# Attention row maxima in pairs of PSUM banks, and the heads written out without a loop

**Profile.** How to read it: one execution, slowest core, us unless ns; L and a number is a source line. 1 busy time by engine, 2 the same in 40 slices (tenths; PEclk the granted TensorE clock), 3 DMA queues, 4 the chain that set the end, 5 groups by cost and what they waited for, 6 DMA issues and landing times. The chain is left out here.

```text
span 1912.5 us, 27152 instructions
## 1 busy us (share of the span) xinstructions
PE 1573.6 (82%) x7649; PEld 872.8 (46%) x7650; DVE 1070.7 (56%) x2240; ACT 779.0 (41%) x1498; POOL 182.5 (10%) x248
## 2 busy tenths in 40 slices
PE   6464999969997999993499999999999998666880
PEld 3132344348785666662254444444443434544550
DVE  2565988663111222225398888787988862632334
ACT  3021777722111121110207777676776775221110
POOL 3520000000300000003000000000000000061106
PEclk9786999977998999997759999999999999688995
DMA  7935311111103888872623112111211100424114
GB/s 241 368 122 160 89 47 42 26 46 67 44 1 118 321 301 301 288 281 74 185 68 90 41 23 44 24 23 24 40 27 24 23 2 1 112 80 132 41 50 132
DMA packets 108698, 197.19 MB, mean 103 GB/s; under 512 B 8958, under 2 KB 80371, under 8 KB 108567
## 3 DMA queue, kind: packets, MB, share of 16 engines
q1 hardware_dynamic: 101633, 180.71, 30.3%
q0 software_dynamic: 4608, 12.59, 2.0%
q10 hardware_dynamic: 2326, 2.31, 0.4%
HBM read 144.69 MB, written 50.36 MB: 102 GB/s over the span
## 5 line engine op out<-in xcount | busy, mean ns | idle before, releaser
L910 DVE TENSOR_REDUCE attend_piece_max<-attend_p_bank 128x1 f32<-128x400 f32 (+3 forms) x1280 | 672.5, 590 | 108.6 <-PE attend_p_bank L798 100.1
L890 ACT ACTIVATE attend_probs<-attend_s_bank 128x512 f32<-128x512 f32 (+1 forms) x1088 | 564.6, 602 | 285.5 <-PE attend_s_bank L809 285.4
L798 PE MATMUL attend_p_bank<-attend_k_st,attend_q_st 62*128 62x400 f32 (+2 forms) x1280 | 409.1, 415 | 56.3 <-DMA attend_k_st<-ones_rows 51.2
L809 PE MATMUL attend_s_bank<-attend_q_st,attend_k_st 64*128 64x512 f32 (+1 forms) x1088 | 384.9, 461 | 35.1 <-ACT attend_probs L890 13.1
L809 PEld LDWEIGHTS attend_s_bank<-attend_q_st,attend_k_st 64*128 64x128 f32 (+1 forms) x1088 | 170.4, 185 | 359.2 <-ACT attend_probs L890 337.1
L826 PE MATMUL attend_o_bank<-attend_probs,attend_v_st 128*32 128x512 f32 (+1 forms) x2176 | 294.5, 614 | 1.4 <-ACT attend_probs L890 1.4
L798 PEld LDWEIGHTS attend_p_bank<-attend_k_st,attend_q_st 62*128 62x128 f32 x1280 | 221.1, 197 | 102.1 <-issue 52.9
L1551 DVE TENSOR_TENSOR slots_hid<-slots_b_bank,slots_g_act 128x512 f32<-128x512 f32 x46 | 31.8, 692 | 160.9 <-PE slots_b_bank L1445 160.9
L1521 ACT ACTIVATE slots_g_act<-slots_a_bank 128x512 f32<-128x512 f32 x46 | 27.5, 597 | 170.8 <-PE slots_a_bank L1445 170.8
L1330 DVE TENSOR_TENSOR share_hid<-share_b_bank,share_g_act 128x512 f32<-128x512 f32 (+1 forms) x40 | 27.5, 691 | 119.9 <-PE share_b_bank L1181 93.9
L1445 PE MATMUL slots_a_bank<-slots_w_up,slots_x_t 128*128 128x512 f32 x184 | 88.4, 603 | 6.4 <-DMA slots_w_up<-in_L_ffn_W_dram 6.4
(11 more groups left out here) (223 smaller groups left out, 1513.4 us busy)
## 6 DMA issues: line engine op xcount, KB each, us to landing
slots_w_up<-in_L_ffn_W_dram SPq DMA_DIRECT2D x46, 1024.0 KB, 6.9
slots_w_dn<-in_L_ffn_W_dram SPq DMA_DIRECT2D x23, 1024.0 KB, 7.1
ctx_raw<-in_mask_BxSxS_ik_dram SPq DMA_DIRECT2D x16, 800.5 KB, 8.3
q_rows<-q_part SPq DMA_DIRECT2D x24, 512.0 KB, 4.3
attend_q_st<-q_rows SPq DMA_DIRECT2D x64, 192.0 KB, 4.5
k_rows<-ctx_k_part SPq DMA_DIRECT2D x12, 800.5 KB, 10.5
attend_k_st<-k_rows SPq DMA_DIRECT2D x32, 300.2 KB, 5.9
sorted<-keep_zeros SPq DMA_DIRECT2D x6, 1024.0 KB, 8.7
```

The costliest lines, as they stand in the source:

```text
L798: last = pe.matmul(bank[:, 0:even(kn)], q_st[rows, slot, t * P:(t + 1) * P].bitcast(F32R), k_st[rows, slot, k0:k0 + even(kn)].bitcast(F32R ...
L809: last = pe.matmul(out, k_st[rows, hs, kt * P:kt * P + kn].bitcast(F32R), q_st[rows, hs, q0:q0 + CH].bitcast(F32R), start=True, stop=not m ...
L890: act.activation(probs[0:kn, (kt + hs) % RING, q0:q0 + CH], s_bank[(NC * kt + c + hs) % RING][0:kn, :], ACT.Exp).then_inc(exp_done, 1)
L910: dve.tensor_reduce(dst, bank_of(i, n)[:, 0:kn], AX.X, ALU.max).then_inc(entry_done, 1)
```

**Timings so far.**

| | before |
|---|---|
| median of three executions | 1938.29 us |
| profiled execution, its own time | 1914.41 us |
| its span in the trace | 1912.5 us |
| PE / DVE / ACT busy over the span | 82% / 56% / 41% |
| maxima reductions on DVE (L910) | x1280, 672.5 us busy |
| maxima matmuls on PE (L798) | x1280, 409.1 us busy |
| layer-1 attention, 1050 to 1100 us (heads written out) | PE 48.27, DVE 45.04, ACT 37.19 us busy, granted clock 1.00 |
| layer-1 attention, 1200 to 1250 us (holds a loop back edge) | PE 45.38, DVE 40.29, ACT 33.14 us busy, granted clock 0.93 |
| layer-0 attention, 280 to 300 us | PE 19.36, DVE 17.88, ACT 14.08 us busy, granted clock 1.00 |
| distance of heads in layer 1, written out | 37.15 to 37.32 us |
| distance of heads in layer 1, in the loop | 37.32 to 37.35 us; 42.57, 42.15 and 41.54 us across the three back edges |
| distance of heads in layer 0 | 12.5 us |

**Task.**

```python
def xattn(l, query, context, mask=None):            # for each layer l
    q, k, v = heads(query @ wq + bq), heads(context @ wk + bk), heads(context @ wv + bv)
    scores = einsum('bhqd,bhkd->bhqk', q, k) / sqrt(16)
    if mask is not None:
        scores = where(mask == 0, -inf, scores)
    p = softmax(scores, axis=-1)
    return einsum('bhqk,bhkd->bhqd', p, v) @ wo + bo

x = x + tanh(g_xattn[0]) * xattn(0, layernorm(x), ctx, mask)
x = x + tanh(g_ffn[0])   * experts_0(layernorm(x))
x = x + tanh(g_xattn[1]) * xattn(1, layernorm(x), ctx)
x = x + tanh(g_ffn[1])   * experts_1(layernorm(x))
```

**Change tried.** Four banks become two pairs. A maxima entry is now the lower and the upper query tile of the same number: two matmuls, one into each bank of a pair, and one DVE instruction that reduces both (128 x 2 x 400 to 128 x 2). In a step TensorE's order becomes scores 0 and 1, a pair, scores 2, a pair, the values matmuls, scores 3, the rest (one pair or none in layer 1, none in layer 0). The transposes of the maxima and of the sums take a pair's two places, as they took two banks before. The loop over heads is kept only for the branch with a full mask, which these inputs don't take; in both layers all heads are written out, on every engine.

```diff
--- before.py
+++ after.py
@@ -380,7 +380,8 @@
 class Keys:
 
 
-    def __init__(self, first, size, pieces, late, maxima_at):
+    def __init__(self, first, size, pieces, late, maxima_at, looped=False):
+        self.looped = looped
         self.first, self.S, self.pieces = first, size, pieces
         self.KT = -(-size // P)
         self.late = late
@@ -610,7 +611,7 @@
         o_sb = sc.sb("o_sb", [P, CH], F32)
         inv_sum = sc.sb("inv_sum", [P, RING, NC, NC], F32)
         s_bank = [sc.ps(f"s_bank{n}", [P, CH], F32) for n in range(RING)]
-        p_bank = [sc.ps(f"p_bank{n}", [P, CH], F32) for n in range(BANKS)]
+        p_pair = [sc.ps(f"p_pair{n}", [P, 2, CH], F32) for n in range(BANKS // 2)]
         o_bank = sc.ps("o_bank", [P, CH], F32)
 
         first_in, stack_in = sc.sem("first_in"), sc.sem("stack_in")
@@ -635,7 +636,7 @@
 
         LOADS = 4
         PER = QT * NP
-        cuts = [PER * s // KT for s in range(KT + 1)]
+        cuts = [PER // 2 * s // KT for s in range(KT + 1)]
         ENTRIES = PER + 4
         assert ENTRIES % BANKS == 0 and (NC * KT) % RING == 1
 
@@ -650,13 +651,9 @@
                 now += ["sums"] * (s == keys.sums_at and tail)
                 steps.append([])
                 for what in now:
-                    n += places(what)
+                    n += 2
                     steps[-1].append((what, n - 1))
             return steps, n
-
-        def places(what):
-
-            return 2 if isinstance(what, str) else 1
 
         def entries_before(i):
 
@@ -667,14 +664,9 @@
         def number_of(entry, *heads):
             return next(n for step in entries(*heads)[0] for what, n in step if what == entry)
 
-        def tile_of(what):
-
-            pair, side = divmod(what, 2)
-            t, c = divmod(pair, NP)
-            return side * (QT // 2) + t, c
-
         def bank_of(i, n):
-            return p_bank[((entries_before(i) if isinstance(i, int) else -6) + n) % BANKS]
+
+            return p_pair[((entries_before(i) if isinstance(i, int) else -6) + n) // 2 % (BANKS // 2)]
 
         def chunk_of(c):
 
@@ -684,11 +676,12 @@
 
             def once(i):
                 body(i, i % RING, i < H, i >= 2, 1 <= i <= H)
-            for i in range(4):
+            for i in range(4 if keys.looped else H):
                 once(i)
-            with eng.Fori(4, H - RING + 1, RING) as j:
-                for u in range(RING):
-                    body(j + u, (4 + u) % RING, True, True, True)
+            if keys.looped:
+                with eng.Fori(4, H - RING + 1, RING) as j:
+                    for u in range(RING):
+                        body(j + u, (4 + u) % RING, True, True, True)
             for i in range(H, H + 2):
                 once(i)
 
@@ -749,10 +742,11 @@
                 for t, n in clears[2 * i - 2:2 * i]:
                     sp.dma_start(scratch["sorted"][l][t * P:(t + n) * P, :].rearrange("(t p) d -> p t d", p=P),
                                  const["zeros"][:, :].unsqueeze(1).to_broadcast([P, n, D])).then_inc(cleared, 16)
-            with sp.Fori(4, H - RING, RING) as j:
-                for u in range(RING):
-                    body(j + u, (4 + u) % RING, True, True, True)
-            for i in range(H - RING, H + 1):
+            if keys.looped:
+                with sp.Fori(4, H - RING, RING) as j:
+                    for u in range(RING):
+                        body(j + u, (4 + u) % RING, True, True, True)
+            for i in range(H - RING if keys.looped else 4, H + 1):
                 body(i, i % RING, True, True, True)
             sp.wait_ge(cleared, 16 * len(clears))
 
@@ -784,20 +778,22 @@
                 bank = bank_of(i, n)
                 if what == "maxima":
                     wait(pe, max_ready, i)
-                    last = pe.transpose(bank[0:QT, 0:P], row_max[:, (slot - 1) % RING, :], const["ident"][:, :])
+                    pe.transpose(bank[0:QT, 0, 0:P], row_max[:, (slot - 1) % RING, :], const["ident"][:, :])\
+                        .then_inc(entry_ready, 2)
                 elif what == "sums":
                     wait(pe, o_copied, i - 1)
                     for b in range(NC):
-                        last = pe.transpose(bank[:, b * P:(b + 1) * P], o_sb[:, b * P:(b + 1) * P],
+                        last = pe.transpose(bank[:, 0, b * P:(b + 1) * P], o_sb[:, b * P:(b + 1) * P],
                                             const["ident"][:, :])
+                    last.then_inc(entry_ready, 2)
                 else:
-                    t, c = tile_of(what)
+                    t, c = divmod(what, NP)
                     k0, kn = PIECES[c]
-                    a, t = divmod(t, QT // 2)
-                    rows = slice(a * SIDE, a * SIDE + ROWS)
-                    last = pe.matmul(bank[:, 0:even(kn)], q_st[rows, slot, t * P:(t + 1) * P].bitcast(F32R),
-                                     k_st[rows, slot, k0:k0 + even(kn)].bitcast(F32R), start=True, stop=True)
-                last.then_inc(entry_ready, places(what))
+                    for a in range(2):
+                        rows = slice(a * SIDE, a * SIDE + ROWS)
+                        pe.matmul(bank[:, a, 0:even(kn)], q_st[rows, slot, t * P:(t + 1) * P].bitcast(F32R),
+                                  k_st[rows, slot, k0:k0 + even(kn)].bitcast(F32R), start=True, stop=True)\
+                            .then_inc(entry_ready, 1)
 
             def scores(h, hs, kt, c):
                 kn, q0 = keys_of(kt), chunk_of(c)
@@ -839,7 +835,7 @@
                     now, before = score_step(i, slot, s, tail, fresh), pv_step(i, slot, s, tail, fresh)
                     if now and now[2] == 0:
                         wait(pe, max_in, i * (16 * PART))
-                    for chunks, first, end in (((0, 1), 0, 2), ((2,), 2, 3), ((3,), 3, None)):
+                    for chunks, first, end in (((0, 1), 0, 1), ((2,), 1, 2), ((3,), 2, None)):
                         if chunks == (3,) and before:
                             times_values(*before)
                         for c in chunks if now else ():
@@ -898,36 +894,38 @@
                 dve.memset(k_st[:, n], 0.0).then_inc(k_zero, 1)
 
             def piece(i, slot, what, n):
-                t, c = tile_of(what)
+                t, c = divmod(what, NP)
                 k0, kn = PIECES[c]
-                dst = piece_max[:, slot, t, c:c + 1]
                 wait(dve, entry_ready, entries_before(i) + (n + 1), apart=masked)
                 if masked:
-                    dve.tensor_tensor_reduce(junk[:, n % BANKS, 0:kn], bank_of(i, n)[:, 0:kn],
-                                             mask[:, t, k0:k0 + kn], 1.0, -3.0e38, ALU.add, ALU.max, dst)\
-                        .then_inc(entry_done, 1)
+                    for a in range(2):
+                        tile = a * (QT // 2) + t
+                        dve.tensor_tensor_reduce(junk[:, (n - 1 + a) % BANKS, 0:kn], bank_of(i, n)[:, a, 0:kn],
+                                                 mask[:, tile, k0:k0 + kn], 1.0, -3.0e38, ALU.add, ALU.max,
+                                                 piece_max[:, slot, tile, c:c + 1]).then_inc(entry_done, 1)
                 else:
-                    dve.tensor_reduce(dst, bank_of(i, n)[:, 0:kn], AX.X, ALU.max).then_inc(entry_done, 1)
+                    dve.tensor_reduce(piece_max[:, slot, t:t + QT // 2 + 1:QT // 2, c], bank_of(i, n)[:, :, 0:kn], AX.X,
+                                      ALU.max).then_inc(entry_done, 2)
 
             def split_max(i, n):
 
                 wait(dve, entry_ready, entries_before(i) + (n + 1))
-                turned = bank_of(i, n)[0:QT, 0:P]
+                turned = bank_of(i, n)[0:QT, 0, 0:P]
                 dve.tensor_scalar(m_part[:, 0].bitcast(F32R), turned, -1.0, None, ALU.mult).then_inc(max_high, 1)
                 wait(dve, max_high, i)
                 dve.scalar_tensor_tensor(out=m_part[:, 1].bitcast(F32R), in0=turned, scalar=-1.0,
                                          in1=m_part[:, 0], op0=ALU.mult, op1=ALU.subtract)\
-                    .then_inc(entry_done, places("maxima"))
+                    .then_inc(entry_done, 2)
 
             def norm(i, slot, n):
 
                 wait(dve, entry_ready, entries_before(i) + (n + 1))
-                sums = bank_of(i, n)[:, :].rearrange("p (b c v) -> p b c v", b=NC, v=VW)
+                sums = bank_of(i, n)[:, 0].rearrange("p (b c v) -> p b c v", b=NC, v=VW)
                 dve.reciprocal(inv_sum[:, slot], sums[:, :, :, DK]).then_inc(inverted, 1)
                 wait(dve, inverted, i - 1, apart=True)
                 out = attn[:, :, bass.ds((i - 2) * DK, DK)].rearrange("p (c b) d -> p b c d", b=NC)
                 dve.tensor_tensor(out, sums[:, :, :, 0:DK], inv_sum[:, slot].unsqueeze(3).to_broadcast([P, NC, NC, DK]),
-                                  ALU.mult).then_inc(entry_done, places("sums"))
+                                  ALU.mult).then_inc(entry_done, 2)
 
```

(7 more changed lines are left out.)

**Predicted.** In layer-1 attention TensorE and the exponentials were taken to hold each other in lock step, DVE close behind. Loop -15.5, pairs on DVE -8 and pairs on TensorE +17 us sum to about -7 us: 1931 us, range 1905 to 1966.

**Effect.** Run time went up by 1.1%.

The changed kernel took 1948.01 us (median of 16 executions, 1944.72 to 1953.67), the kernel before in the same session 1935.76 us (16 executions, 1915.61 to 1949.67): a ratio of 1.011, 95% interval 1.0083 to 1.0138. The change made the kernel slower by about 1.1%, where 7 us less had been forecast. Two executions can be compared line by line: the profiled one of before took 1914.41 us (span 1912.5), that of after 1947.52 us (span 1945.8), 33.3 us more. Executions of the kernel before scatter over 34 us here, and over 25 us in a later session, where the lower ones had a mean granted clock of 0.90 and the higher ones of 0.89; its profiled one is a low one, so the traces show a larger difference than the medians.

The account below looks back on a forecast made before the run.

Parts of the forecast that it names:

- Step 1, the loop: Layer-1 head loop: unrolling drops three back edges (14 us) and 1 to 2 us of register waits, about -15.5 us.
- Step 2, TensorE: Values matmuls wait for a second, overlapping maxima matmul: 0.07 us per layer-1 step, 0.04 per layer-0 step, +17 us.
- Step 3, DVE: Maxima reductions on DVE: a pair takes 0.93 us instead of 1.01, saving 0.3 us a head over 32 heads, -8 us.
- its way to slower: Second maxima matmul doesn't overlap, 0.21 us a step, some +44 us; pairs freed two at a time add waits; near 1970.

**Why the prediction was wrong.**

The forecast was 1931 us, within a range of 1905 to 1966, as the sum of three terms: -15.5 us for the loop, -8 us for less work on DVE, +17 us for one more maxima matmul ahead of the values matmuls. (The second term was worked out as 0.3 us a head over 32 heads, which is 9.6; that changes nothing here.) Measured were 1948.01 us, 1.1% more than before. The time lies in the range, but on the other side of the kernel before.

**The main cause.** TensorE waits for DVE to give a pair of banks back. With two pairs in the place of four banks, the maxima matmuls ahead of the values need the pair two places back, and both its banks come free only at the end of one instruction. Call a step the stretch from one group of values matmuls to the next: in it come the last scores matmul, maxima, the first two scores matmuls of the next key tile, a pair, the third scores matmul, a pair, and the values. In the steps with three pairs (6 of 13 in a layer-1 head) the maxima matmuls ahead of the values therefore begin 0.66 us after the third scores matmul, where 0 to 0.24 us are seen without the wait, and the step takes 3.22 us instead of about 2.77; six such steps are 2.7 us, just what a head grew by (37.15 to 39.85 us). With the same TensorE work and a DVE reduction over half the columns in layer 1 (0.53 instead of 0.93 us) the wait of TensorE's weight loads for DVE fell from 24.3 us in 300 to 0.4 and heads to 37.07 us apart, so 37.6 us came back between the first and the last head of layer 1. The kernels with all heads written out, with and without pairs, differ by 52.6 us of span. Of these, 47.6 lie in the attention, from the first maxima reduction to the last copy of the accumulator: 40.1 in layer 1 (37.3 of it between its first and last head) and 7.5 in layer 0 (12.32 to 12.78 us a head). The other 5 lie in stages that the change doesn't touch. In layer 0, reducing and giving back the banks of a pair one by one brought a head to 12.56 us, so about half of that cost is the same wait; the other half no run isolates.

**Step 1, the loop: the mechanism held without pairs.** The forecast read the distance of heads across a back edge (42.57 against 37.33 us) as the loop's cost, and put nothing down for layer 0. With the heads written out and nothing else changed, the span fell by 19.3 us, 17.8 of it in layer 1 and 2.5 in layer 0, where 15.5 had been forecast. At the edge the trace of before shows this on TensorE's weight loads and matmuls:

```profile
1213.71 0.40 PEld L809 LDWEIGHTS attend_s_bank<-attend_q_st,attend_k_st 64*128 64x128 f32 x2 [3.50 <-issue]
1213.71 0.90 PE L809 MATMUL attend_s_bank<-attend_q_st,attend_k_st 64*128 64x512 f32 x2 [3.11 <-issue]
```

TensorE stands for 3.1 us with nothing to wait for that the profile shows (2.7 and 2.9 us at the other two edges), and in the 50 us around it the granted clock is 0.93 instead of 1.00. The queues that fetch instructions moved four packets from 1209 to 1214 us, where from 1190 to 1205 they moved one (queue: packets, MB, share):

```profile
q14 instruction: 3, 0.02, 1.7%
q8 instruction: 1, 0.02, 1.2%
```

With the pairs in, writing out the heads saved 16.2 us, but not for this reason: the loop with pairs has the same three back edges, they cost 1.0 to 2.3 us, and TensorE stands nowhere in them for longer than 0.9 us. The instruction queues moved less there too. First the kernel before from 1220 to 1570 us, then the loop with pairs from 1250 to 1600:

```profile
q8 instruction: 25, 0.41, 0.5%
q14 instruction: 28, 0.23, 0.2%
...
q14 instruction: 14, 0.11, 0.1%
```

Most of the 16.2 us (13.0) lay in layer 0 instead, 9.8 of it in its last two heads, in most of which the granted clock was 0.50. The Trainium skill (Runtime: NRT & Kernel Launch, section Instruction fetch mechanics) says that a taken branch to a target outside the fetched window stops the engine until the code has been fetched; the traces agree with that, as the pause comes with packets of the instruction queues and is gone both with the heads written out and with the loop that fetched less. What in the loop with pairs made it fetch less, no run shows.

**Step 2, TensorE: the mechanism was right, the size too large.** The values matmuls wait for one more maxima matmul than before, and 0.07 us a layer-1 step was put down for it. Where no wait for DVE comes between, it is 0.60 to 0.62 us from the third scores matmul to the values, with two maxima matmuls, against 0.55 and 0.61 with one. With DVE's reduction made shorter, heads with two maxima matmuls there are 37.07 us apart, against 37.15 with one and single banks. The two use different row halves and overlap, so the 17 us stand against nothing that shows.

**Step 3, DVE: this one failed.** It took a pair's reduction to be 0.93 us instead of 1.01, which is what was measured, and concluded that less work on DVE means shorter waits, 8 us in all; with the term for TensorE the pairs were to cost 9 us, and they cost 47.6 in the attention. But the banks then come back two at a time after 0.93 us, and no longer one at a time after 0.51. The forecast named this only as an addition to its way to slower, without a price. With the pairs kept, but each bank reduced and given back by itself, the span was 1926.4 us instead of 1945.8 and a head 38.75 us instead of 39.85, although DVE then works longer. The other 1.6 us of a head go with the order, which wants both banks ahead of the values; that part is argued from what the two kernels still differ in, and no run takes it alone. The Trainium skill (TensorEngine Tiling (Array Packing), section PSUM Bottleneck) says that splitting the array speeds up TensorE but not the emptying of PSUM, which may then become the limit. Here the traces agree: with the emptying made shorter and the same matmuls, a head took 2.8 us less.

**What a check from the rows would have been.** In a step with three pairs, DVE of the changed kernel begins on the pair behind the last scores matmul 0.8 us after that matmul begins, and needs 0.99 us for it; the third scores matmul comes 1.18 us after the same start. So the pair is missing by 0.6 us each time. Most of this could be had from the kernel before. There the last scores matmul begins at 1204.40, and the second maxima matmul behind it ends at 1205.08:

```profile
1204.74 0.34 PE L798 MATMUL attend_p_bank<-attend_k_st,attend_q_st 62*128 62x400 f32 x1
```

With the 0.93 us forecast for a pair, the two banks come back at 1206.01 at the earliest, and the third scores matmul begins at 1205.58: an estimate of 0.4 us too late, in 6 steps of each head.

**Not settled.** The traces differ by 33.3 us, the medians by 12. The kernel before has executions near 1917 and near 1937 us, at clocks of 0.90 and 0.89; all 16 of the changed kernel ran at 0.904 to 0.911. The kernel before, profiled again on another chip, took 1925.87 us, with 8.1 of its 10.8 us over the first trace behind the attention. Why the kernels with one reduction for each pair ran into the lower clock in none of 24 executions, and those that reduce bank by bank did, no run shows.

**What to carry to other kernels.**

When buffers are joined so that one instruction can empty two, work out when the joined buffer comes back and set it against the moment at which the producer wants it; a consumer that got cheaper in total can still hold the producer up. Do this for the step with the most entries, not for the mean. Two changes of opposite sign in one edit hide each other: by the spans, the heads written out alone took the kernel from 1912.5 to 1893.2 us, and the pairs with them to 1945.8.

**What the runs showed of the hardware.**

- Two maxima matmuls on different row halves behind a scores matmul cost as much time up to the next full-height matmul as one: 0.60 to 0.62 against 0.55 and 0.61 us.
- Back to back, a reduction of 2 x 400 fp32 columns from two PSUM banks takes 0.93 us (three in 2.79), one of 400 takes 0.507 (ten in 5.07); of 2 x 512 it is 1.18 us (two in 2.36). One by itself takes 0.99 us for 2 x 400.
- The back edge of a loop over three heads cost 4.2 to 5.2 us in the kernel before (4.5 to 6.3 on another chip), with TensorE standing for 2.7 to 3.1 us and packets of the instruction queues beside it. With the pairs it cost 1.0 to 2.3 us, with no such stop.
- The same two heads at the end of layer 0 took 15.77 and 16.26 us where the granted clock was 0.50 in most of them (378 to 403 us, in the loop with pairs), and 12.02 and 10.26 us where it was 1.00.
